# Multi-query attention: a head waits for its own projection, and the side work of a batch is placed by tables

## The edit

The tables at the head of the stage now name the unit of every piece, counted from the start of the batch that the piece belongs to (ahead) or follows (behind); numbers over 31 lie in that batch itself. The projections are reordered to K, V, then heads 0 to 7, and stand at units 14, 18, 22, 23, 26, 28, 30 and 32, 34, 35, so that those of heads 5, 6 and 7 come after the batch's first units (0, 2 and 3). The first unit of each head waits for its own projection. The turns of x move to units 5 and 10, the output projections to 14, 18, 22, 26, the input statistics from unit 30 to 21 and their inverse root on GpSimd from 31 to 30, the scaling of the output from unit 29 to 31 and the residual sum from 30 to 31. The instructions of each piece are unchanged. The wait for all ten projections of a batch still stands ahead of the next turn of x.

```diff
@@ -1335,8 +1335,11 @@
     XR = 4
-    PROJ = H + 1
-    SLOTS = PROJ + 1
+    SLOTS = H + 2
+    PE_AT = dict(turn=(5, 10), proj=(14, 18, 22, 23, 26, 28, 30, 32, 34, 35), out=(14, 18, 22, 26))
+    DVE_AT = dict(stats=-11, scale=1, proj=(16, 19, 23, 24, 27, 28, 31, 32, 34, 35), out=27)
+    ACT_AT = dict(turn=(6, 9), out=(13, 17, 23, 25), rows=31)
+    POOL_AT = dict(rstd=-2, scale=28, sum=31)
     rows_of = lambda a: a.rearrange("b (p t) d -> b p t d", t=NT)
@@ -1379,11 +1382,17 @@
-        def at(u, first, step, n):
-            i = u - first
-            return [i // step] if i >= 0 and i % step == 0 and i // step < n else []
+        def ahead(n, at):
+            b = (n - at) // PER + 1
+            return [b] if (n - at) % PER == 0 and 0 <= b < NB else []
+        def behind(n, at):
+            o = (n - at) // PER - 1
+            return [o] if (n - at) % PER == 0 and 0 <= o < NB else []
+        N_SLOTS = range(NU + PER)
@@ -1445,8 +1454,9 @@
                         nc.vector.tensor_scalar(kT[:, b % 2, :], kT[:, b % 2, :], SCALE, None, ALU.mult).then_inc(proj_used, 1)
-                    elif i < PROJ:
-                        nc.vector.scalar_tensor_tensor(qT[:, b % 2, i - 1, :], pX[:, :], bq[:, i - 1:i], peT[:, :], ALU.add, ALU.add)\
+                    elif i > 1:
+                        h = i - 2
+                        nc.vector.scalar_tensor_tensor(qT[:, b % 2, h, :], pX[:, :], bq[:, h:h + 1], peT[:, :], ALU.add, ALU.add)\
                             .then_inc(proj_used, 1)
@@ -1487,26 +1497,26 @@
                 for i in range(SLOTS):
-                    projected(0, i)
+                    if DVE_AT["proj"][i] < PER:
+                        projected(0, i)
                 stats(1)
-                for n in range(NU + 3):
-                    b, u = n // PER, n % PER
+                for n in N_SLOTS:
                     if n < NU:
...
                         inverse(n - 1)
-                    if n >= 3:
+                    if 3 <= n < NU + 3:
                         evacuate(n - 3)
-                    if b + 1 < NB:
-                        if u == 1:
-                            scale(b + 1)
-                        for i in at(u, 10, 2, SLOTS):
-                            projected(b + 1, i)
-                    if b + 2 < NB and u == PER - 2:
-                        stats(b + 2)
-                    if 1 <= b < NB and u == 27:
-                        y_stats(b - 1)
-                y_stats(NB - 1)
+                    for b in ahead(n, DVE_AT["scale"]):
+                        scale(b)
+                    for i in range(SLOTS):
+                        for b in ahead(n, DVE_AT["proj"][i]):
+                            projected(b, i)
+                    for b in ahead(n, DVE_AT["stats"]):
+                        if b >= 2:
+                            stats(b)
+                    for o in behind(n, DVE_AT["out"]):
+                        y_stats(o)
@@ -1548,20 +1558,20 @@
                     turned(0, k)
-                for n in range(NU + PER):
-                    b, u = n // PER, n % PER
+                for n in N_SLOTS:
                     if n < NU:
...
                         output((n - 8) // NT)
-                    if b + 1 < NB:
-                        for k in at(u, 5, 2, KD):
-                            turned(b + 1, k)
-                    if b:
-                        for t in at(u, 10, 5, NT):
-                            raw_y(b - 1, t)
-                        if u == 29:
-                            y_norm(b - 1)
+                    for k in range(KD):
+                        for b in ahead(n, ACT_AT["turn"][k]):
+                            if b:
+                                turned(b, k)
+                    for t in range(NT):
+                        for o in behind(n, ACT_AT["out"][t]):
+                            raw_y(o, t)
+                    for o in behind(n, ACT_AT["rows"]):
+                        y_norm(o)
@@ -1583,9 +1593,9 @@
                         pe.wait_ge(w_in, 16 * 7)
-                    if i < PROJ:
+                    if i != 1:
                         for k in range(KD):
-                            wt = wkv[:, k, 0:DH] if i == 0 else wq[:, k, (i - 1) * DH:i * DH]
+                            wt = wkv[:, k, 0:DH] if i == 0 else wq[:, k, (i - 2) * DH:(i - 1) * DH]
                             last = nc.tensor.matmul(pX[:, :], wt, xnT[:, k, :], start=(k == 0), stop=(k == KD - 1))
@@ -1596,8 +1606,8 @@
                     b, h, q = units[n]
-                    if n % PER == 0:
-                        pe.wait_ge(proj_used, SLOTS * (b + 1))
+                    if q == 0:
+                        pe.wait_ge(proj_used, SLOTS * b + 3 + h)
                     if n >= 2:
@@ -1635,23 +1645,25 @@
                 for i in range(SLOTS):
-                    project(0, i)
-                for n in range(NU + PER):
-                    b, u = n // PER, n % PER
+                    if PE_AT["proj"][i] < PER:
+                        project(0, i)
+                for n in N_SLOTS:
                     if n < NU:
...
                         weigh((n - 7) // NT)
-                    if b + 1 < NB:
-                        for k in at(u, 4, 2, KD):
-                            turn_x(b + 1, k)
-                        for i in at(u, 9, 2, SLOTS):
-                            project(b + 1, i)
-                    if b:
-                        for t in at(u, 9, 5, NT):
-                            out_project(b - 1, t)
+                    for k in range(KD):
+                        for b in ahead(n, PE_AT["turn"][k]):
+                            if b:
+                                turn_x(b, k)
+                    for i in range(SLOTS):
+                        for b in ahead(n, PE_AT["proj"][i]):
+                            project(b, i)
+                    for t in range(NT):
+                        for o in behind(n, PE_AT["out"][t]):
+                            out_project(o, t)
@@ -1684,16 +1696,16 @@
                 rstds(1)
-                for n in range(NU + PER):
-                    b, u = n // PER, n % PER
-                    if b + 2 < NB and u == PER - 1:
-                        rstds(b + 2)
+                for n in N_SLOTS:
+                    for b in ahead(n, POOL_AT["rstd"]):
+                        if b >= 2:
+                            rstds(b)
                     if n < NU:
                         normalize(n)
-                    if b and u == 28:
-                        y_scales(b - 1)
-                    if b and u == 30:
-                        add_rows(b - 1)
+                    for o in behind(n, POOL_AT["scale"]):
+                        y_scales(o)
+                    for o in behind(n, POOL_AT["sum"]):
+                        add_rows(o)
         sc.clear()
```

## The computation

```python
# stage 2 of 8; x is 8 batches of 512 rows of 256; 8 heads of 128, one shared K and V
def attn(x, Wq, bq, Wkv, bkv, Wo):          # x arrives layer-normed
    q = (x @ Wq + bq).reshape(B, T, 8, 128)
    k, v = split(x @ Wkv + bkv)             # 128 columns each
    q = transpose(q, (0, 2, 1, 3)) + pe     # sinusoidal positions
    k = k + pe
    scores = einsum('bhqd,bkd->bhqk', q, k) / sqrt(128)
    probs = softmax(where(causal, scores, lowest))
    out = transpose(einsum('bhqk,bkd->bhqd', probs, v), (0, 2, 1, 3)).reshape(B, T, 1024)
    return out @ Wo
x = x + layernorm(attn(layernorm(x), ...))
```

## Where the time went without the edit

| what | value |
|---|---|
| median of 3 runs | 5104.31 us (5101.53 to 5113.79) |
| the profiled execution's own time | 5128.7 us |
| span of the profiled execution | 5127.0 us |
| TensorE matmul busy, whole program | 4101.3 us (80%) |
| VectorE, ScalarE, GpSimd busy | 2496.6, 1998.0, 2022.4 us (49%, 39%, 39%) |
| granted TensorE clock, mean | 0.887 of full speed |

### One profiled run, no edit

The page is one execution under the profiler, slowest core; times in us unless marked ns, Lnnn a source line. Parts: engine busy times, 40 slices in busy tenths (PEclk is TensorE's granted clock), DMA queues, the critical chain, the costliest instruction groups (busy, mean ns, idle before and its releaser), DMA issues. The chain is left out here.

```text
span 5127.0 us, 65161 instructions
## 1 busy us (share of the span) xinstructions
PE 4101.3 (80%) x23438; PEld 2832.8 (55%) x23438; DVE 2496.6 (49%) x4367; ACT 1998.0 (39%) x3621; POOL 2022.4 (39%) x2049
## 2 busy tenths in 40 slices
PE   5698779658999970993688876967988888799995
PEld 2576367435666650992344444535666667655663
DVE  5432561224444448224456552227889888511222
ACT  3212412232332320222455551227888888212222
POOL 4424032221222220664112211117999889441223
PEclk9767887779999985996899998988999999799998
DMA  4631161110000024995344321010121111632224
GB/s 124 201 118 31 34 208 38 55 69 10 9 17 9 9 68 146 264 297 148 102 119 124 91 77 60 29 47 28 44 64 52 48 46 48 193 107 68 46 46 122
DMA packets 311729, 438.12 MB, mean 85 GB/s; under 512 B 68870, under 2 KB 225862, under 8 KB 307286
## 3 DMA queue, kind: packets, MB, share of 16 engines
q1 hardware_dynamic: 288902, 403.60, 25.7%
q0 software_dynamic: 22512, 30.36, 3.2%
HBM read 303.84 MB, written 130.03 MB: 85 GB/s over the span
## 5 line engine op out<-in xcount | busy, mean ns | idle before, releaser
L3136 POOL TENSOR_TENSOR mamba_hC<-mamba_h_t,mamba_cb 128x512 f32<-128x512 f32 x512 | 671.4, 1338 | 81.9 <-DVE mamba_h_t L2689 80.0
L2689 DVE TENSOR_TENSOR_SCAN mamba_h_t<-mamba_dA,mamba_pB 128x512 f32<-128x512 f32 x512 | 596.5, 1206 | 118.8 <-PE mamba_pB L3028 54.9
L3028 PE MATMUL mamba_pB<-ident,mamba_dBT 128*128 128x128 f32 x2048 | 326.4, 283 | 57.8 <-DVE mamba_h_t L2689 51.9
L2845 ACT ACTIVATE mamba_dA<-mamba_delta,mamba_a_neg 128x512 f32<-128x512 f32 x512 | 358.1, 716 | 13.1 <-DVE mamba_h_t L2689 12.3
L3028 PEld LDWEIGHTS mamba_pB<-ident,mamba_dBT 128*128 128x128 f32 x2048 | 239.2, 144 | 193.6 <-issue 106.4
L3037 PE MATMUL mamba_pY<-ident,mamba_hC 128*128 128x128 f32 x2048 | 319.7, 280 | 17.7 <-POOL mamba_hC L3136 15.6
L1667 POOL TENSOR_SCALAR mqa_prob<-mqa_prob,mqa_rinv 128x128 f32<-128x128 f32 (+3 forms) x256 | 137.6, 538 | 484.4 <-DVE mqa_rinv L1464 483.8
L2034 DVE TENSOR_REDUCE mha_nmax<-mha_pM 128x1 f32<-128x384 f32 (+3 forms) x352 | 217.2, 639 | 223.8 <-PE mha_pM L2316 221.2
L1525 ACT ACTIVATE mqa_prob<-mqa_pS,mqa_nmax 128x128 f32<-128x128 f32 (+3 forms) x256 | 134.9, 527 | 458.7 <-DVE mqa_nmax L1458 458.7
L2153 ACT ACTIVATE mha_prob<-mha_pW 128x512 f32<-128x512 f32 (+1 forms) x352 | 191.0, 562 | 231.4 <-PE mha_pW L2334 229.6
L1458 DVE TENSOR_REDUCE mqa_nmax<-mqa_pS 128x1 f32<-128x128 f32 (+3 forms) x256 | 124.8, 488 | 315.5 <-PE mqa_pS L1605 312.8
(11 more groups left out here) (564 smaller groups left out, 9448.4 us busy)
## 6 DMA issues: line engine op xcount, KB each, us to landing
expert_w<-in_L_ffn_W SPq DMA_DIRECT2D x48, 1024.0 KB
delta_shared<-delta_w SPq DMA_DIRECT2D x64, 576.0 KB, 4.6
mamba_cb<-mamba_c SPq DMA_DIRECT2D x128, 256.0 KB, 3.1
mha_qkT<-mha_parts_d SPq DMA_DIRECT2D x96, 256.0 KB
delta_w<-delta_wst SPq DMA_DIRECT2D x32, 576.0 KB, 2.8
expert_w<-in_L_ffn_W SPq DMA_DIRECT2D x48, 256.0 KB
top_w<-in_L_ffn_w SPq DMA_DIRECT2D x24, 512.0 KB
top_slots<-top_y SPq DMA_DIRECT2D x1, 9159.0 KB, 43.1
```

What stands on the lines that cost most here:

```text
L2689: nc.vector.tensor_tensor_scan(h_t[:, n % RH, :], dA[:, n % RA, :], pB[n % 2][:, :], 0.0, ALU.mult, ALU.add).then_inc(z["scan_ready"], 1)
L2845: nc.scalar.activation(dA[:, n % RA, :], delta[:, a % 2, ct, :], ACT.Exp, scale=a_neg[:, ct, s:s + 1])\
L3028: last = nc.tensor.transpose(pB[n % 2][:, tok(t)], dBT[:, r % RS, t, ct * P:(ct + 1) * P], c.ident[:, :])
L3136: nc.gpsimd.tensor_tensor(hC[:, n % RO, :], h_t[:, n % RH, :], cb[:, r % RC, :], ALU.mult)\
```

## Measured

Run time went down by 1.3%.

| what | before | after |
|---|---|---|
| median | 5107.58 us (4 runs) | 5042.05 us (4 runs, 5016.24 to 5061.00) |
| ratio, with 95% interval | 1 | 0.9868 (0.9822 to 0.9915) |
| the profiled execution's own time | 5128.7 us | 5045.8 us |
| matmul busy, whole program | 4101.3 us | 4059.2 us |
| granted TensorE clock, mean | 0.887 | 0.891 |

The changed kernel is faster by 65.5 us. (The median before is of four runs here, of three in the table further up.) The forecast was 5064 us, between 5046 and 5086, so the direction was right and the size was not: 40 us were forecast. Two further comparisons gave ratios of 0.9865 (0.9825 to 0.9904) and 0.9862 (0.9803 to 0.9920).

The account below looks back on a forecast made before the run. TensorE was taken as the limit, with only its 40.3 us of standing still to win. 36 us from waits plus 7 us of clock minus 3 us of handshakes made 40 us, so 5064 us, between 5046 and 5086.

Parts of the forecast that it names:

- TensorE is the limit: Between first and last scores TensorE is over nine tenths busy; a new order can win only its 40.3 us standing still.
- the projections, more than the moved pieces, do it: At batch boundaries, five projections between units 28 and 3 keep TensorE busy while other engines catch up; 27.7 us nearly all go.
- The waits, forecast at 36 us: Between first and last scores, 36 of 40.3 us of TensorE waits go: probabilities, exponentials, second turn, shared PSUM tile.
- 2 to 3 us for waits that stay in the opening: The seven projections opening the first batch keep about 0.4 us of shared PSUM tile wait each, 2 to 3 us.
- The clock was forecast at 7 us: After boundary stops the lower clock loses 1.7 us each; at four or five boundaries, 7 us come back.
- The 3 us for new handshakes: New waits between engines, such as ScalarE at unit 9 for the turn at unit 10, may cost 3 us.
- The rival: Units 0 to 3: VectorE's late projections and x scaling make TensorE wait 3 us per boundary; about 5125 us; slower: 0.04.

Follow-up runs that it names:

- the kernel with the short opening: Changed kernel with only K, V and head 0 projected ahead of the first batch's units: 5018.41 us and 5024.38 us; with useless matmuls ahead 5039.19 us.

## Afterwards

### Why the prediction was wrong in size and right in direction

The main cause of the gain, outright: the kernel before made TensorE stand still at every batch boundary, where it had no side work of its own while the other engines had theirs. The change puts projections there. A steady batch (from the first unit of one batch to that of the next) fell from 88.68 to 79.00 us, in which TensorE is busy for all 79.00 at full clock, and the attention stage from 715.1 to 643.3 us. That is 71.7 us, against 65.5 us between the medians of the whole program (43 to 91 us by the interval of the ratio).

The step that failed: the forecast took as all that can be won the idle time that TensorE's records show between the first and the last scores, 36 of 40.3 us, and 7 us of clock. In that stretch the same matmuls became 61 us shorter, and the opening (from the K projection to the first unit) and the tail (behind the last unit), which had no term, gave the rest.

- That TensorE is the limit: right. Useless matmuls at the boundaries of the kernel before, some 8.6 us in a batch, lengthened the batch by only 2.5 us and removed the waits for probabilities.
- That the projections, more than the moved pieces, do it: right. With the pieces (statistics, inverse root, output scaling, residual sum) put back, a batch took 80.5 us; with the pieces moved alone, 85.2 to 86.8 us.
- The waits, forecast at 36 us: all but 0.8 us went, but this term was mis-sized, because a record of idle time doesn't hold all that a wait costs. From the first unit to the last, lengths fell by 55.8 us, although three more projections (5.2 us) now stand there: 61.0 us for the same work. The recorded waits fell by 40.4 us and the clock explains 5 to 7, so some 14 to 16 us are in no record. A batch of the kernel before in which the clock never fell shows it alone: it took 87.53 us, 8.53 more than after, with 6.39 us of recorded waits. The same in small: where a wait of 0.38 us was taken away alone, four units fell from 9.84 to 9.19 us. With the wait the overlap of neighbouring matmul records, 0.16 us, is gone, and the projection behind it takes 0.10 us longer. The Trainium skill says why this can be (TensorE: Matmul & The Clock Gate, Step-by-step: what each phase is for): the drain of one matmul overlaps the fill of the next, and an isolated one can't hide its drain. The Trainium skill (Perfetto Trace Analysis, Tensor Engine Instruction (MATMUL, LD_WEIGHTS)) adds that the end of a matmul in a profile is estimated. The 0.64 us for 0.38 agree with both. At this 0.26 us each, the 45 waits that went would make some 12 us (an estimate); that the unrecorded time is all of this kind was not shown.
- The opening was taken as nearly unchanged. It came out 9.8 us shorter, of which 5.2 us of projections only moved into the first batch, so 4.6 us were won. Three slots left it, each of which took 2.83 us there against 1.72 us in the units, and the scores no longer wait for the last slot. With all ten projections back in the opening the stage took 6.9 us more, since the first batch then also waits for exponentials. The forecast's 2 to 3 us for waits that stay in the opening were taken from a sum that holds none of the opening: its rows begin with the first scores.
- The tail wasn't counted, since the table of waits that the sum used ended with the last scores. There the kernel before waited 1.55 + 2.43 us and then worked at the lower clock. The tail fell by 6.2 us, and with the residual sum and the three other pieces put back it lost all of that again.
- The clock was forecast at 7 us, 1.7 us at each of four or five boundaries. It fell at four, to a mean of 0.83 over 10 us each. This term was about right: with the four pieces moved alone, and with all ten projections kept before the batch, batches with the same waits differed by 1.6 and 1.7 us with and without a fall. In the kernel before itself they differed by 1.1 us, in part since the batch without a fall had a wait of 0.28 us for VectorE's copies that the others had not. So 5 to 7 us, all in the units.
- The 3 us for new handshakes: nothing of the kind showed. The rival, by which VectorE with projections and the scaling of x in units 0 to 3 would hold TensorE up, didn't come: the scaling runs beside a projection of 1.88 us, and no wait of TensorE stands there.

Put together: 40 us forecast, of which the 3 us of handshakes were not there; the 36 + 7 us for waits and clock came out as 61.0 us; and the opening with 4.6 us and the tail with 6.2 us had no term of their own.

That the total came out only 4 us below the range is no merit of the forecast. The range allowed a gain of 58 us, and the stage gained 71.7; the total hides part of this, since the first stage alone varies by up to 43 us between profiles.

One part of the change carried more than the text of the forecast said. The wait for a head's own projection gives nothing alone (batch 88.66 us), but without it no projection may stand in units 0 to 3, and with all ten kept before the batch the stage took 678.8 us, 35.5 more than the kernel after.

### What to carry to other kernels

When the limiting engine stands still for other engines' side work, move some of its own side work into that stretch, even across the border that a coarse wait draws; a finer wait that is worth nothing alone can be what allows it. Sum what a new order can win by lengths (from the start of one batch to the start of the next, against the time of the same matmuls where nothing waits) and not by recorded waits alone, and carry the sum over opening and tail. Where the limiting engine is busy for all of a batch, as here for 79.00 of 79.00 us, moves of side work can win nothing more inside it, only at the ends: a shorter opening gave 3 us more, seen in the length of the stage in two profiles of three.

### What the runs showed of the hardware

- A recorded wait of TensorE of 0.38 us between matmuls cost 0.64 us, in three places of each batch alike. In a stream of transposes and projections without a wait, the next matmul started 0.11 us after one whose record lasts 0.27 us; this overlap goes with the wait.
- A fall of the granted clock behind a boundary (a mean of 0.83 over 10 us) lengthened a batch with the same waits by 1.6 us in one kernel and 1.7 us in another.
- The clock rose at different times in the opening of the same kernel. In one profile of the kernel with the short opening it was at 0.50 (1.2 GHz) until after 1138 us, with TensorE busy for 3.8 of each 5 us; in the other it was at 1.00 (2.4 GHz) from 1120 us, 5 us after the K projection had begun. The difference was 5.7 us of stage. The rise came 23.5 us behind the stage's first matmul in the one and 9.8 us behind it in the other. The Trainium skill (TensorE: Matmul & The Clock Gate, What's actually happening) says that the point of the transition varies by 500 ns either way; these two profiles agree that it varies, but by 14 us, with TensorE only partly busy until then.
- At the batch boundaries the same stop of 1.25 and 3.12 us was followed by a clock of 1.00 in one batch and 0.83 in another, both as the mean of 10 us. The two stretches in the profile before:

```profile
1343.00:1353.00 10.00, 7.74 (x43) 5.41 (x44) 6.57 (x19) 4.37 (x12) 4.23 (x8) 1.00 0.29 98
1519.00:1529.00 10.00, 8.43 (x38) 5.56 (x38) 5.92 (x18) 3.46 (x10) 3.86 (x7) 0.83 0.30 102
```
